# Decay rows by transfer, an fp32r depool product, and routed state products moved into the gate banks

**Trace summary.** One profiled execution on the slowest core, in us unless ns is written; L12 is line 12 of the kernel. 1 busy time (PEld: TensorE's weight loads), 2 busy tenths in 40 slices (PEclk: granted clock), 3 DMA queues, 4 the chain that ended last, 5 costly groups with the idle time before them and its releaser, 6 DMA issues.

```text
span 2294.0 us, 48692 instructions
## 1 busy us (share of the span) xinstructions
PE 2222.4 (97%) x15983; PEld 1669.3 (73%) x15983; DVE 1976.1 (86%) x4315; ACT 1326.7 (58%) x2527; POOL 1088.6 (47%) x888
## 2 busy tenths in 40 slices
PE   5499999999999999999999999999999999999997
PEld 3377777777777777777777777777777777777775
DVE  5788988988888888888888898898898898888886
ACT  1465655655655655655665565565565566565563
POOL 4544544444444444544544544454454444444452
PEclk8699999999999999999999999999999999999999
DMA  4233233233233223323323323323323323323320
GB/s 125 42 43 38 34 45 43 27 44 46 25 43 46 26 43 46 27 42 46 27 41 46 28 40 46 32 37 45 40 29 45 46 25 44 46 25 43 46 13 16
DMA packets 45041, 91.10 MB, mean 40 GB/s; under 512 B 9108, under 2 KB 9204, under 8 KB 45016
## 3 DMA queue, kind: packets, MB, share of 16 engines
q1 hardware_dynamic: 39968, 89.20, 31.0%
q10 hardware_dynamic: 5048, 1.59, 0.3%
HBM read 57.22 MB, written 16.78 MB: 32 GB/s over the span
## 4 chain that ended last, share of the span: by engine, by line
PE 95%; DVE 3%; issue 1%; ACTq 0%; ACT 0%; POOL 0%; DMA 0%; DVEq 0%; POOLq 0%
PE pair_r L734 11%; PE pair_r L736 10%; PE pair_r L735 10%; PE pair_a L749 6%; PE pair_a L886 5%; PE pair_o L728 4%; PE pair_o L945 3%; PE pair_r L772 3%; PE pair_r L728 3%; PE pair_o L757 3%; PE pair_o L764 3%; PE pair_o L949 3%; PE pair_o L946 3%; PE pair_a L780 2%; PE pair_o L787 2%; PE pair_o L879 2%
## 5 line engine op out<-in xcount | busy, mean ns | idle before, releaser
L454 POOL TENSOR_TENSOR gate_lo<-gate_l,gate_hi 128x512 fp32r<-128x512 f32 x128 | 163.8, 1301 | 302.2 <-ACT gate_hi L601 302.2
L440 POOL TENSOR_TENSOR rs_a<-var_a,minus_half 128x2 f32<-128x2 f32 x64 | 45.2, 706 | 414.8 <-DVE var_a L1115 414.8
L559 ACT CAST xhat_hi<-pair_o 128x512 fp32r<-128x512 f32 x64 | 37.6, 587 | 234.0 <-PE pair_o L728 234.0
L641 ACT ACTIVATE v_e<-pair_r,onehot_rs 128x512 f32<-128x512 f32 x256 | 155.2, 690 | 15.2 <-PE pair_a L886 15.2
L485 POOL TENSOR_TENSOR state<-state,dec_first 128x1280 f32<-128x1280 f32 x64 | 149.6, 2337 | 9.2 <-DVE dec_first L1296 3.4
L462 POOL TENSOR_TENSOR kt<-k,e1m 128x512 f32<-128x512 f32 x64 | 83.7, 1308 | 136.0 <-ACT e1m L621 136.0
L472 POOL TENSOR_TENSOR o_rs<-o_var,minus_half 128x8 f32<-128x8 f32 x64 | 128.8, 2012 | 6.8
L583 ACT ACTIVATE gate_l<-gate_l 128x1024 f32<-128x1024 f32 x64 | 67.9, 1061 | 109.5 <-DVE gate_l L1148 109.5
L886 PE MATMUL pair_a<-v_e,kt 128*64 128x256 f32 x1024 | 126.4, 389 | 3.5 <-DVE o L1216 3.5
L470 POOL TENSOR_TENSOR o<-o,g_silu 128x512 f32<-128x512 f32 x64 | 81.9, 1280 | 99.3 <-ACT q L633 99.3
L886 PEld LDWEIGHTS pair_a<-v_e,kt 128*64 128x64 f32 x1024 | 68.5, 138 | 79.6 <-issue 48.5
(11 more groups left out here) (384 smaller groups left out, 7794.0 us busy)
## 6 DMA issues: line engine op xcount, KB each, us to landing
ctx<-in_ctx SPq DMA_DIRECT2D x64, 512.0 KB, 3.6
xs<-in_x SPq DMA_DIRECT2D x64, 256.0 KB, 3.7
depool_last<-depool SPq DMA_DIRECT2D x64, 256.0 KB, 11.1
out<-x_late SPq DMA_DIRECT2D x64, 256.0 KB, 2.0
ctx<-in_L_xattn_W_in SPq DMA_DIRECT2D x1, 1024.0 KB, 6.7
q<-in_L_ffn_Wq SPq DMA_DIRECT2D x2, 256.0 KB, 7.2
state<-in_L_ffn_Wo SPq DMA_DIRECT2D x4, 128.0 KB, 7.9
b_in_s<-in_L_xattn_b_in ACTq DMA_DIRECT2D x1, 256.0 KB
```

What stands on the lines that cost most here:

```text
L454: g.tensor_tensor(gate_lo[:, z, :], gate_l[:, z, :], gate_hi[:, z, :].bitcast(F32), ALU.subtract).then_inc(s[lo], 1)
L641: last = sc.mul(v_e[:, e, :], bank[3][:, :], onehot_rs[:, e:e + 1])
```

**Starting point.**

| what | value |
|---|---|
| median of 3 runs | 2296.98 us (2294.97 to 2298.64) |
| profiled execution, its own time | 2295.77 us |
| its span | 2294.0 us |
| PE (TensorE matmul) busy | 2222.4 us, 97% |
| DVE (VectorE) busy | 1976.1 us, 86% |
| ACT (ScalarE) busy | 1326.7 us, 58% |
| POOL (GpSimd) busy | 1088.6 us, 47% |
| mean granted TensorE clock | 0.987 of full speed |

**Reference program.**

```python
# cross part: depool = scan of decayed, normalised context rows, gathered by "plug"
a = exp(-dt); u = dt * bcoef * (h_patch / dt)
s_t = a * s_{t-1} + u_t
x = x + depool[plug] + rmsnorm(layernorm(x)) @ W_in + b_in
# attention part, chunks of 64 tokens, for the dense gates and for each expert's
g = cumsum(gk, axis=1); g_last = g[:, -1]
o_intra = tril((q * exp(g)) @ (k * exp(-g)).T) @ v
chunk_kv = (k * exp(g_last - g)).T @ v;  decay = exp(g_last)
o_inter = (q * exp(g)) @ S;  S = S * decay + chunk_kv
o = o_dense + o_sparse.sum(experts)
out = x + (o * rsqrt(mean(o*o) + eps) * norm_w * silu(g)) @ Wo
```

**Modification.** The decay rows of the dense gates no longer come from products. Rows 0 and 127 of e1m (the exponential of minus the running gate sums) and the exponentiated first row of the gates are copied by three small transfers under the eight routed rows, which still come from products; the eleven rows are transposed together, and VectorE takes a reciprocal and a product to make the dense decays of them. The depool weights and the scaled context are split in high and low parts, and the float32 depool product becomes three fp32r products. The context has one buffer in place of two, depool shares the storage of e1m, and the residual that of xs. The routed state products move from behind the depool product to behind the routed read products, into the two gate banks; VectorE adds them to the state between the two halves of the read sums. The dense state products go to another bank. In the set-up W_in gets four stage tiles, Wv is loaded after Wo has been split, and the state is zeroed after the last split.

```diff
 # SyncE, each step
-                at(sp, s["resid_made"], t - 2)
+                at(sp, s["x1_made"], t - 2)
                 sp.dma_start(xs[:, par, :], ...)
+                twice(sp, s["lo_split"], t - 1, 1)
-                sp.dma_start(ctx[:, par, :], ctx_rows[bass.ds(row, P), :]).then_inc(ctx_loaded[par], 16)
+                sp.dma_start(ctx[:, :], ctx_rows[bass.ds(row, P), :]).then_inc(ctx_loaded[par], 16)
+                    at(sp, s["kt1_made"], i - 1)
+                    at(sp, s["lead_made"], i - 1)
+                    sp.dma_start(dec_rows[ROUTED:ROUTED + 1, :], e1m[0:1, :]).then_inc(s["dense_in"], 16)
+                    sp.dma_start(dec_rows[ROUTED + 1:ROUTED + 2, :], e1m[P - 1:P, :]).then_inc(s["dense_in"], 16)
+                    sp.dma_start(dec_rows[ROUTED + 2:ROUTED + 3, :], gate_l[0:1, 0, :]).then_inc(s["dense_in"], 16)
 # GpSimd
+                    g.tensor_tensor(ctx_lo[:, :], ctx[:, 0:D], ctx_hi[:, :].bitcast(F32), ALU.subtract)
+                    g.tensor_tensor(dep_lo[:, :], w_depool[:, :], dep_hi[:, :].bitcast(F32), ALU.subtract)
-                    g.tensor_tensor(resid[:, :], depool[:, :], xs[:, pa, :], ALU.add)
+                    g.tensor_tensor(xs[:, pa, :], depool[:, :], xs[:, pa, :], ALU.add)
 # ScalarE
+                    sc.copy(ctx_hi[:, :], ctx[:, 0:D])          # ahead of the gates' exponential
+                    sc.copy(dep_hi[:, :], w_depool[:, :])       # behind the rounding of the gates
+                    act.wait_ge(s["dep_moved"], 16 * b + 16)    # ahead of e1p, e1m
+                    sc.activation(gate_l[0:1, 0, :], gate_l[0:1, 0, :], ACT.Exp, scale=1.0 / NORMALIZER)
-                    sc.copy(dec[:, pb, :, :, :], bank[2][:, 0:2 * PAIRS * SLOTS]...)
+                    sc.copy(dec[:, pb, :, :, 1:SLOTS], turned[:, :, 0:ROUTED]...)
+                    sc.copy(dec[:, pb, :, :, 0], turned[:, :, ROUTED:ROUTED + 2]...)
+                    sc.copy(dec_lead[:, :], turned[:, :, ROUTED + 2])
 # TensorE
                     routed(1, pair_a).then_inc(s["o_made"], 1)
+                    at(pe, s["l_made"], c + 1)
+                    for bk, prs, made in ((0, (0, 1), s["kv0_made"]), (1, (2, 3), s["kv1_made"])):
+                        ...                                     # the 16 routed state products
                     at(pe, s["o_base_t_made"], c)
                     turn(4, o_base_t)
+                    at(pe, s["kv0_added"], c)
                     mm(bank[0][:, :], cum_mat1[:, :], gate_hi[:, 0, :], start=True, stop=False)
+                    at(pe, s["kv1_added"], c)
                     mm(bank[1][:, :], cum_mat2[:, :], gate_hi[:, 1, :], start=True, stop=False)
-                    mm(bank[4][:, :], w_depool[:, :], ctx[:, pa, 0:D], start=True, stop=True)
-                    for bk, prs, made in ((6, (0, 1), s["kv0_made"]), (5, (2, 3), s["kv1_made"])):
-                        ...                                     # the 16 routed state products
+                    mm(bank[4][:, :], dep_hi[:, :], ctx_hi[:, :], start=True, stop=False)
+                    mm(bank[4][:, :], dep_hi[:, :], ctx_lo[:, :], start=False, stop=False)
+                    mm(bank[4][:, :], dep_lo[:, :], ctx_hi[:, :], start=False, stop=True)
-                    for z, sums in ((0, half_r), (1, z2_half)): # four products, 10 rows
+                    sums = z2_half                              # two products, 8 rows
+                    dense_rows(pe, b)                           # ahead of the transposes of kt1 and the rows
 # VectorE
                         (four sums of the first half of the reads)
+                        if half == 0:                           # for both banks
+                                at(dve, kv_made, c)
+                                ve.tensor_tensor(kept, kept, bank[bk][:, :]..., ALU.add).then_inc(kv_added, 1)
                         (four sums of the second half)
+                    at(dve, s["kt1_made"], b)
+                    dense_rows(dve, b)
                     ve.scalar_tensor_tensor(depool[:, :], depool_last[:, :], carry_w[:, 0:1], bank[4][:, :], ...)
-                    (the same two additions to the state, from banks 6 and 5)
+                    ve.reciprocal(dec[:, pb, 1, :, 0], dec[:, pb, 1, :, 0])
+                    ve.tensor_tensor(dec[:, pb, 0, :, 0], dec[:, pb, 0, :, 0], dec_lead[:, :], ALU.mult)
```

More of the change, by code:

```diff
@@ L105, in xattn_ffn @@
         xs = sb("xs", [P, 2, D])
-        ctx = sb("ctx", [P, 2, DG])
+        ctx = sb("ctx", [P, DG])
+        ctx_hi, ctx_lo = (sb(n, [P, D], F32R) for n in ("ctx_hi", "ctx_lo"))
         stat = sb("stat", [P, 6])
@@ L125, in xattn_ffn @@
         cum_mat = decay_w
-        depool = sb("depool", [P, D])
+        dep_hi, dep_lo = (sb(n, [P, P], F32R) for n in ("dep_hi", "dep_lo"))
         depool_last = sb("depool_last", [P, D])
@@ L169, in xattn_ffn @@
         e1m = sb("e1m", [P, D])
-        resid = e1m
+        depool = e1m
         o_base_t = e1p
@@ L177, in xattn_ffn @@
         kt2 = sb("kt2", [P, D])
-        dec_rows = k1[0:2 * SLOTS, :]
+        ROUTED = 2 * NE
+        ROWS = ROUTED + 3
+        dec_rows = k1[0:ROWS, :]
         q1_t = sb("q1_t", [P, PAIRS, P])
@@ L208, in xattn_ffn @@
         hi_no = scratch[1][:, 3, 0:NCOL]
-        w_stage = [[depool, q2, q1, k1], [x1, e1p, e1m, e2p], [o, e2m, q1_t[:, :, :].rearrange("p a t -> p (a t)"), k2_exp]]
+        w_in_t = [o, e2m, q1_t[:, :, :].rearrange("p a t -> p (a t)"), k2_exp]
         wo_rows = [xs[:, 1, :], depool_last[:, :], *(state[:, :, :, :].rearrange("p a s d -> p (a s d)")[:, j * D:(j + 1) * D] for j in range(2))]
+        w_stage = [[ctx[:, 0:D], q2, q1, k1], [x1, e1p, e1m, e2p], wo_rows]
         w_low = kt1[:, :, :].rearrange("p a n -> p (a n)").rearrange("p (c n) -> p c n", c=KC)
-        w_in_rows = ctx[:, :, :].rearrange("p a n -> p (a n)").rearrange("p (c n) -> p c n", c=KC)
-        w_in_t = w_in_rows
         lo_no = scratch[2][:, 0, 0:NCOL]
@@ L269, in summed, with twice, dense_rows @@
             eng.wait_ge(s["o_sum"], (2 * NE + 1) * tile + parts)
+        def twice(eng, semaphore, tile, part):
+            if not isinstance(tile, int) or tile >= 0:
+                eng.wait_ge(semaphore, 2 * tile + part)
+        def dense_rows(eng, tile):
+            if not isinstance(tile, int) or 0 <= tile < NT:
+                eng.wait_ge(s["dense_in"], 48 * tile + 48)
         def heads(a):
@@ L302, in _, with load_w @@
             sp.dma_start(lens_i[B * LCF:NCOL, 0:TAIL], lens[:, LCF * P:PLEN]).then_inc(s["lens_in"], 16)
-            sp.dma_start(w_in_rows, w_in.rearrange("(c p) n -> p c n", p=P)).then_inc(s["w_in_in"], 16)
-            for stage, src in zip(w_stage, (wq, wk, wv)):
+            for k in range(KC):
+                sp.dma_start(w_in_t[k][:, :], w_in[k * P:(k + 1) * P, :]).then_inc(s["w_in_in"], 16)
+            def load_w(stage, src, landed):
                 for k in range(KC):
-                    sp.dma_start(stage[k][:, :], src[k * P:(k + 1) * P, :]).then_inc(s["weights_in"], 16)
+                    sp.dma_start(stage[k][:, :], src[k * P:(k + 1) * P, :]).then_inc(landed, 16)
             wo_by_head = wo.rearrange("(a m j d) n -> m j d a n", a=2, m=2, j=2)
@@ L426, in _ @@
                     g.tensor_tensor(lo[:, k, :], stage[k][:, :], hi[:, k, :].bitcast(F32), ALU.subtract).then_inc(s["weights_split"], 1)
+            pool.wait_ge(s["weights_split"], 3 * KC)
+            g.memset(state[:, :, :, :], 0.0)
+            g.memset(depool_last[:, :], 0.0).then_inc(s["zeroed"], 1)
             def step(i, u):
@@ L455, in step @@
                                         ALU.subtract).then_inc(s[lo], 1)
+                if live(a):
+                    twice(pool, s["hi_rounded"], a, 2)
+                    g.tensor_tensor(dep_lo[:, :], w_depool[:, :], dep_hi[:, :].bitcast(F32), ALU.subtract).then_inc(s["lo_split"], 1)
                 if live(b):
@@ L474, in step @@
                     at(pool, s["dep_copied"], a)
[L475 to L478, removed]
+                    twice(pool, s["ctx_scaled"], a, 1)
+                    g.tensor_tensor(xs[:, pa, :], depool[:, :], xs[:, pa, :], ALU.add).then_inc(s["resid_made"], 1)
                     at(pool, s["x1_var"], a)
@@ L528, in _ @@
             for k in range(KC):
-                sc.mul(w_in_t[:, k, :], bank[4 + k][:, :], g_res_s[:, k:k + 1]).then_inc(s["w_in_scaled"], 1)
+                sc.mul(w_in_t[k][:, :], bank[4 + k][:, :], g_res_s[:, k:k + 1]).then_inc(s["w_in_scaled"], 1)
             for k in range(KC):
@@ L580, in step @@
                     sc.mul(q1[:, :], bank[7][:, :], rs2[:, pb:pb + 1]).then_inc(s["q1_copied"], 1)
+                if live(a):
+                    twice(act, s["ctx_scaled"], a, 2)
+                    at(act, s["dep_made"], a - 1)
+                    sc.copy(ctx_hi[:, :], ctx[:, 0:D]).then_inc(s["hi_rounded"], 1)
+                if live(b):
                     at(act, s["z_neg"], b)
@@ L602, in step @@
```

(89 more changed lines are left out.)

53 lines of the change are left out of this document (30 added, 23 removed).

**Effect.** Change in run time: +4.8%.

The changed kernel took 2408.15 us (median of 4 runs, 2406.42 to 2412.90), the kernel before 2297.28 us (4 runs, 2294.97 to 2298.64). The ratio is 1.0485, with a 95% interval of 1.0472 to 1.0498. The forecast was 2259 us, in a range of 2245 to 2278 us.

The account below looks back on a forecast made before the run. TensorE was taken to bound the kernel, with 95% of the chain that ended last. Savings of 53 us, 13 us of gate-sum waits and 2 us of set-up gave 2297 - 53 + 13 + 2, about 2259 us, range 2245 to 2278.

Parts of the forecast that it names:

- What TensorE saves: TensorE, each tile: decay-row products 0.46 us less, depool product 0.17, W_in product 0.20; together 0.83 us, 53 us over 64 tiles.
- The gate sums' wait for the two state additions: TensorE's gate sums wait for two VectorE state additions of 0.68 us each; taken as 0.2 us a tile, 13 us.
- The set-up: Ahead of the tiles: Wv loaded later and the state zeroed behind the last weight split; taken as 2 us.
- the state products "only move": On TensorE: the state products, 1.88 us, change place only; no saving or cost counted for their own time.
- The slower case: Two additions delay VectorE's tail about 1.4 us, x1 comes late; stall 1 us beyond 0.83 saved, about 2310 us; slower 0.06.
- The slack of 1.5 us at x1: In the kernel before, x1 was read as ending only 1.5 us ahead of its transposes on TensorE.
- the new ScalarE work: On ScalarE: rounding, one exponential row and split copies, claimed to fit into idle time; no cost counted.

**Why the prediction was wrong.**

**What TensorE saves: right, and a little more.** The forecast took 0.83 us a tile: 0.46 for the two decay-row products, 0.17 for depool in three fp32r passes, 0.20 for a W_in product that no longer follows float32 work. Measured were 0.46 us, 0.26 and 0.13, and 0.10 more in the v product: 0.95 us a tile, or 61 us. (A steady tile took 34.12 us before and not the 34.4 us of the forecast, on which no term rests.)

**The gate sums' wait for the two state additions: right.** TensorE's gate sums write the banks that the moved state products now use, so they wait until VectorE has added these to the state. Forecast 0.2 us a tile, measured 0.25. The set-up, forecast at 2 us, is not resolved: the first store of the result came at 157.51 us before and 158.94 us after, but in the further runs with the changed kernel's set-up it came anywhere from 154.42 to 159.53 us.

**The step that failed: that the state products "only move", and that the wait in the gate sums was the whole price.** This is the main cause. The move brings TensorE to the transposes of kt1 by 1.88 us sooner, and the savings by another 0.95, less 0.25 for the gate sums. There it waits until VectorE has added the dense state products to the state. From the transposes of o's base to that point TensorE needs 13.03 us before and 10.45 us after, waits left out; VectorE ends the addition 12.20 us after the same mark before, and 11.60 and 12.36 us after, in the two tiles of a loop pass. Before, TensorE came 0.8 us late, and nothing waited; now it comes 1.2 and 1.9 us too soon. The traces show waits of 1.13 and 1.95 us, 96 us in 62 tiles. That the move does it was shown by itself: the kernel before with the move alone took 2378.91 us against 2296.27 us (ratio 1.0364), and the changed kernel with the move undone took 2297.29 us (ratio 1.0005). With the move alone most of the idle time lay at another wait for the same late VectorE: 0.83 and 0.92 us a tile for its depool addition, whose bank the dense state products still used, and 0.21 us at the transposes of kt1. With the dense addition put first on VectorE the changed kernel took 2326.79 us, so 81 of its 111 us hung on when that one addition ends.

**Why VectorE was not sooner, though two additions of 0.67 us had left the stretch.** They had run beside GpSimd's residual addition (depool plus the input rows) at no cost. The VectorE instruction behind them, the scaling of o, needs a power that GpSimd forms right ahead of the residual addition. Before, that power had ended 0.94 us when the scaling began; with the move VectorE stands 0.27 us for it, and the residual addition begins as the power ends, the scaling 0.11 us behind it, in the two tiles of a loop pass alike. The scaling, which reads two tiles of SBUF, then takes 1.71 us instead of 0.88. With GpSimd's addition cut to 8 columns (the rest left out) it took 0.69 us, and the kernel 2307.54 us, 101 us less than the changed kernel; waits of 0.1 and 0.9 us at the transposes of kt1 were left in the two tiles. The Trainium skill states in "GPSIMD Engine Reference", section 1, Specifications, that GpSimd shares its SBUF interfaces with VectorE and contends with VectorE instructions that have two SBUF inputs. The traces agree: in the kernel before, an addition with one input in PSUM took 0.67 us beside the same GpSimd instruction. The forecast looked up neither who runs beside whom nor where each VectorE instruction would land after the move. The 1.95 us of one tile in two comes the same way: there the product of q and its gates met a GpSimd product and took 1.75 us, in the other tile 0.65.

**The clock: not in the forecast.** It fell to 1.2 GHz in 21 stretches of 3.4 or 6.8 us between 130 and 2275 us, none in the kernel before, and lengthened 21 tiles by 42 us together. Each stretch began within 1.8 us behind the end of a wait of about 1.95 us. The Trainium skill's "TensorE: Matmul & The Clock Gate", Part 1, has the clock follow how busy TensorE has lately been. The traces agree: with the dense addition first, where the longest wait for x1 was 1.4 us, none was left between 130 and 2200 us.

**The slower case was named, with the wrong size and odds.** The forecast's slower case was a late x1, about 2310 us, at a chance of 6%. x1 was late, but the wait for the dense addition came ahead of it and hid it: with that wait taken out of TensorE the kernel took 2384.44 us and waited for x1 instead, 0.97 and 1.77 us. The slack of 1.5 us at x1 that the forecast read was set beside a delay of VectorE alone, and not beside TensorE's coming 2.6 us sooner. It was also read at the wrong instruction: the transposes of o wait for x1 too, as their bank holds the product that x1 reads, and before they began 1.04 us behind it. And 2310 us is what a stall of about 1 us in all would give against the 0.83 us saved; a stall of 1 us a tile beyond these, as the forecast words it, is 2361 us.

**The rest of the change would not have brought the gain either.** The forecast put the new ScalarE work at nothing, as it would fit into idle time; it did not. Decay rows by transfer and the fp32r depool product without the move took 2297.29 us: TensorE's work was 0.67 us a tile shorter, and two waits of 0.71 us together took it back. One is for a ScalarE copy behind the rounding of the depool weights, one for a routed state addition on VectorE. The three decay-row transfers were not at fault: VectorE's depool, which waits for them, followed its predecessor without idle time.

What stays open is how far the kernel can go. With the dense addition first and GpSimd's addition cut short it took 2303.94 us, TensorE waiting at other places; which order of VectorE's and GpSimd's work would keep TensorE busy was not tried. Nor was it tried to have GpSimd's power done sooner, with or without the residual addition behind it.

**What to carry to other kernels.**

When work is taken from the busiest engine, or moved forward on it, list its later waits with the slack of each: what it gains beyond the slack of the next wait turns into idle time, and here the slack was 0.8 us against 2.6 us. A move that is free on the engine that bounds the kernel changes which instructions of two other engines run side by side, and a VectorE instruction that reads two SBUF tiles can double its time there. A wait for a bank should move with the tile that lies in the bank; ask also which wait stands behind the one that is removed.

**What was not expected of the hardware.**

Beside waits of about 1.8 to 1.95 us, one in every second tile, TensorE's clock fell to half now and then, in a kernel in which it is over 90% busy. In the changed kernel 31 waits between 130 and 2275 us were over 1.6 us (29 of about 1.95 and two of 1.75), and each of the 21 stretches at half clock began under 1.8 us behind one of about 1.95; none began behind one of the 29 waits of about 1.13 us. With TensorE's wait for the dense state addition taken out, each of the 24 stretches between 150 and 2200 us began within 1.6 us of the end of a wait of 1.69 to 1.81 us, all behind it but one, which began 0.1 us ahead. In the runs whose longest steady wait was 1.4 us or less the clock stayed at full. In the changed kernel a wait of this size cost what it lasted and, in two cases of three, another 2 us.
